# The input's norm and the first layer's attention inputs in one block, weights loaded one block earlier, output stored by quarters, another order in layer 1

**Profile.** One profiled execution on the slowest core, in us unless ns is written; L12 is line 12 of the kernel. 1 busy time (PEld: TensorE's weight loads), 2 busy tenths in 40 slices (PEclk: granted clock), 3 DMA queues, 4 the chain that ended last, 5 costly groups with the idle time before them and its releaser, 6 DMA issues. The chain is left out here.

```text
span 1826.5 us, 19512 instructions
## 1 busy us (share of the span) xinstructions
PE 1686.7 (92%) x6936; PEld 695.3 (38%) x6944; DVE 1314.1 (72%) x1815; ACT 1240.6 (68%) x1607; POOL 107.7 (6%) x151
## 2 busy tenths in 40 slices
PE   5699999999999999997999799997898999897998
PEld 2133333333333333332444366553233333333665
DVE  4677777777777777761433238865999999995997
ACT  2488888888888888885434376344886757762663
POOL 1000111111100111021000100000000000000000
PEclk7799999999999999999899889998999999998999
DMA  3400101010000100001331121120444534441000
GB/s 117 122 6 13 24 13 24 12 24 12 18 18 7 30 1 12 7 1 47 61 69 58 34 60 48 40 41 14 141 153 155 167 133 165 146 156 35 1 1 24
DMA packets 52026, 100.79 MB, mean 55 GB/s; under 512 B 8151, under 2 KB 21558, under 8 KB 51780
## 3 DMA queue, kind: packets, MB, share of 16 engines
q1 hardware_dynamic: 51930, 99.54, 18.7%
HBM read 91.55 MB, written 7.87 MB: 54 GB/s over the span
## 5 line engine op out<-in xcount | busy, mean ns | idle before, releaser
L785 DVE TENSOR_REDUCE best<-quad 128x2 f32<-128x1024 f32 x256 | 309.7, 1221 | 130.4 <-PE quad L575 128.0
L699 ACT ACTIVATE weights<-quad 128x1024 f32<-128x1024 f32 x256 | 255.4, 1027 | 28.9 <-PE quad L600 28.5
L108 PE MATMUL quad<-xn,l_w1s 128*128 128x512 f32 x288 | 150.4, 630 | 11.5 <-DMA l_w2s<-in_F_w 7.1
L2545 ACT ACTIVATE l_hid<-quad,l_w1s 128x512 f32<-128x512 f32 x112 | 74.9, 686 | 98.9 <-PE quad L108 98.2
L617 PE MATMUL quad<-weights,values 128*32 128x512 f32 x1024 | 136.4, 605 | 0.4 <-ACT weights L699 0.4
L2407 PE MATMUL quad<-l_st,ident 128*128 128x512 f32 x256 | 119.4, 594 | 5.8 <-DVE l_st L2611 5.8
L108 PE MATMUL quad<-q,wf 128*128 128x512 f32 x256 | 121.5, 607 | 0.7 <-DVE mk L756 0.3
L2453 PE MATMUL quad<-l_hid,l_w2s 128*128 128x512 f32 x224 | 109.0, 621 | 14.0 <-DVE l_hid L2642 14.0
L108 PE MATMUL quad<-hid,wf 128*128 128x512 f32 x256 | 116.6, 599 | 0.0
L643 ACT ACTIVATE hid<-quad,col 128x512 f32<-128x512 f32 x128 | 84.7, 686 | 21.7 <-PE quad L108 21.5
L108 PE MATMUL quad<-sq_all,mean_w 128*128 128x512 f32 x176 | 95.8, 642 | 1.8 <-ACT sq_all L1334 0.9
(11 more groups left out here) (384 smaller groups left out, 3025.2 us busy)
## 6 DMA issues: line engine op xcount, KB each, us to landing
l_bs<-xd_dram SPq DMA_DIRECT2D x32, 512.0 KB, 5.1
l_c_rows<-xd_dram SPq DMA_DIRECT2D x32, 512.0 KB, 4.9
l_cs<-comb SPq DMA_DIRECT2D x28, 512.0 KB, 4.8
end_cs<-comb SPq DMA_DIRECT2D x32, 256.0 KB, 3.9
l_cs<-comb SPq DMA_DIRECT2D x32, 256.0 KB, 3.4
wf<-in_L_f SPq DMA_DIRECT2D x16, 256.0 KB, 2.7
l_w1s<-in_F_w SPq DMA_DIRECT2D x28, 129.0 KB, 2.1
l_w2s<-in_F_w SPq DMA_DIRECT2D x28, 128.0 KB, 2.2
```

What stands on the lines that cost most here:

```text
L108: last = nc.tensor.matmul(out[:, c:c + BANK], lhsT, rhs[:, c:c + BANK], start=(n == 0), stop=(n == len(pairs) - 1))
L699: nc.scalar.activation(weights[p % BUFS][:, slot, :, :].rearrange("p a t -> p (a t)"), doubles.of("weigh", m, i), ACT.Exp, scale=scale).th ...
L785: nc.vector.tensor_reduce(heads[:, :, slot, qt, c], doubles.of("search", m, i).rearrange("p (a t) -> p a t", a=2), AX.X, ALU.max).then_inc ...
L2545: nc.scalar.activation(hid[j % HIDS][:, f, :], ring.of("hidden", j, f), ACT.Gelu, bias=w1s[p][:, F + f:F + f + 1]).then_inc(hidden_read, 1)
```

**Starting point.**

| quantity | value |
|---|---|
| median of 3 runs | 1824.28 us |
| profiled execution | 1828.21 us |
| its span | 1826.5 us |
| TensorE (PE) busy | 1686.7 us, 92% |
| VectorE (DVE) busy | 1314.1 us, 72% |
| ScalarE (ACT) busy | 1240.6 us, 68% |
| `start` and `attention_inputs` (0 to 54 us): PE busy | 23.32 us |
| `layer_0_branches` (54 to 848 us): PE busy | 776.58 us of 794 |
| most of layer 2 (1252 to 1650 us): PE and DVE busy | 359.29 and 383.31 us of 398 |

**Computes.**

```python
x = L0_attn_x                                       # [4, 512, 128]
for i in range(4):
    xn = _layernorm(x, axis=-1)                     # over the 128 values
    x = x + attn[i](xn) + ffn[i](xn)

# attn[0]: 8 blocks of linear attention with a net, 128 -> 512 -> 128
# ffn[0]:  attention with 16 heads of 8 values over 2 x 1024 tokens, a norm, 8 experts:
qkv = x @ wi.T + bi;  q, k, v = jnp.split(qkv, 3, axis=-1)
attn = jax.nn.softmax(jnp.einsum('bhqd,bhkd->bhqk', q, k) / jnp.sqrt(hd), axis=-1)
o = jnp.einsum('bhqk,bhkd->bhqd', attn, v)
# attn[1]: gated recurrence with 4 heads and 64 slots; ffn[1]: 8 experts, the best two
# attn[2]: selective state space, 256 channels x 16 states; ffn[2]: 14 experts, the best two
# attn[3]: causal attention, one head of 128; ffn[3]: a gated net with values rounded to fp4
```

**Modification.**

- `start` and `attention_inputs` become one block, `inputs`. All of its weights, and the first weights of `layer_0_branches`, are issued right behind the input. q and k are computed by quarters as the norm delivers them. ACT writes the first bf16 part straight from PSUM and the second from the rest; DVE computes the rest from PSUM and the third part, with one instruction each. The values' bias is added by one instruction for each half instead of eight.
- Only the 12 stores of the first half are made in `inputs`. The 12 of the second half are issued by `layer_0_branches`, from buffers (`qs`, `ks` 1 and 2) that it needs only once these stores are over.
- The first weights of layers 1, 2 and 3 are loaded one block earlier: in `layer_0_end` and in the two norms between layers. Layer 1 loads its router ahead of its other weights, and waits for the weights of its queries and keys only where it uses them.
- The plan of layer 1 has other numbers throughout (only a few are shown).
- `finish` is gone: the output is stored by quarters of 512 tokens inside `layer_3_branches`, each as soon as it is complete.

```diff
+        self.ahead = self.sb("ahead", [P, 768])
...
-def residual_norm(core, name):
+def residual_norm(core, name, ahead):
     nc = core.nc
+    norm = QuarterNorm(core, name)
     with nc.Block() as block:
         @block.sync
         def _(sp):
+            ahead.load(sp)
...
+                load_ones(0)
+                for p in range(3):
+                    for i in range(2):
+                        stacks.store(sp, 1, i, p)
+                sp.wait_ge(stacks.stored[1], stacks.all_stored)
+                for n in range(1, BUFS):
+                    load_ones(n)
+                    load_set(n)
...
+    def store(self, sp, h, i, p):
+        rows = self.drams[i][h].rearrange("g j (t d) x -> t (g j) d x", d=HD)
+        for t in range(TERMS):
+            if self.orders[i][t] == p:
+                sp.dma_start(rows[t], self.part[h][i][p]).then_inc(self.stored[h], 16)
...
+def inputs(core, x_in, loads, weights, stacks, full, values, later, w_out, out_dram, out_w):
     nc = core.nc
+    sem = lambda n: core.sem(f"in_{n}")
+    x_landed, built = [sem(f"x_landed{c}") for c in range(QUARTERS)], sem("built")
+    ready, first_done, rest_done, second_done, third_done, v_ready, v_done = (
+        sem(n) for n in ("ready", "first_done", "rest_done", "second_done", "third_done", "v_ready", "v_done"))
+    values_set, w_out_set = sem("values_set"), sem("w_out_set")
+    norm = QuarterNorm(core, "start_norm")
+    slot = lambda c: core.slot[c // 2][c % 2]
+    bank = lambda c, i: norm.banks[c][i]
+    part = lambda c, i, p: stacks.part[c // 2][i][p][:, c % 2 * QUARTER:c % 2 * QUARTER + QUARTER]
+    bias = lambda i: weights.col[:, i:i + 1]
+    with nc.Block() as block:
+        @block.sync
+        def _(sp):
+            for c in range(QUARTERS):
+                sp.dma_start(quarter(core.x, c), quarter(x_in, c)).then_inc(x_landed[c], 16)
+            loads(sp)
+            sp.wait_ge(w_out_set, 1)
+            for j in range(GH):
+                sp.dma_start(w_out[32 * j:32 * j + HD, :, :], out_dram[j]).then_inc(out_w, 16)
+            for p, done in enumerate((first_done, second_done, third_done)):
+                for i in range(2):
+                    sp.wait_ge(done, 2 + i + 1)
+                    stacks.store(sp, 0, i, p)
+            sp.wait_ge(stacks.stored[0], stacks.all_stored)
+        @block.gpsimd
+        def _(pool):
+            link = chained(pool, built)
...
+            nc.gpsimd.memset(w_out[:, :, :], 0.0).then_inc(w_out_set, 1)
+            nc.gpsimd.memset(values[:, :, :, HD:32], 0.0).then_inc(values_set, 1)
+            pool.wait_ge(values_set, 1)
+            nc.gpsimd.memset(values[:, :, :, HD:HD + 1], 1.0).then_inc(values_set, 1)
+        @block.tensor
+        def _(pe):
+            pe.wait_ge(built, 4)
+            def centre(c):
+                pe.wait_ge(x_landed[c], 16)
+                norm.centre(pe, c)
+            def queries_and_keys(c):
+                if c == 0:
+                    pe.wait_ge(weights.qk_landed, 32)
+                pe.wait_ge(norm.scaled, c + 1)
+                for i in range(2):
+                    product(nc, bank(c, i), [(weights.wqk[:, i * D:(i + 1) * D], quarter(core.xn, c))]).then_inc(ready, 1)
+            def attention_values(h):
+                pe.wait_ge(rest_done, 2 * h + 2)
+                for t in range(KT):
+                    last = nc.tensor.matmul(slot(h)[:, t * D:(t + 1) * D], half(core.xn, h)[:, t * P:(t + 1) * P], weights.wv[:, :],
+                                            start=(t % 4 == 0), stop=(t % 4 == 3), skip_group_check=True)
+                last.then_inc(v_ready, 1)
+            centre(0)
+            centre(1)
+            norm.variance(pe, 0)
+            centre(2)
+            norm.variance(pe, 1)
+            centre(3)
+            norm.variance(pe, 2)
+            queries_and_keys(0)
+            norm.variance(pe, 3)
+            queries_and_keys(1)
+            queries_and_keys(2)
+            pe.wait_ge(weights.v_landed, 32)
+            attention_values(0)
+            queries_and_keys(3)
+            attention_values(1)
+        @block.scalar
+        def _(act):
+            act.wait_ge(built, 7)
+            def first(c):
+                if c == 0:
+                    act.wait_ge(weights.qk_landed, 32)
+                for i in range(2):
+                    act.wait_ge(ready, 2 * c + i + 1)
+                    nc.scalar.activation(part(c, i, 0), bank(c, i), ACT.Identity, bias=bias(i)).then_inc(first_done, 1)
+            def second(c):
+                for i in range(2):
+                    act.wait_ge(rest_done, 2 * c + i + 1)
+                    nc.scalar.activation(part(c, i, 1), full[c][i][:, :], ACT.Identity).then_inc(second_done, 1)
+            nc.scalar.preload_act_table_set(LN_EXP)
+            norm.square(act, 0)
+            norm.square(act, 1)
+            norm.inverse_root(act, 0)
+            norm.square(act, 2)
+            norm.inverse_root(act, 1)
+            norm.square(act, 3)
+            norm.inverse_root(act, 2)
+            first(0)
+            norm.inverse_root(act, 3)
+            first(1)
+            second(0)
+            first(2)
+            second(1)
+            first(3)
+            second(2)
+            second(3)
+        @block.vector
+        def _(dve):
+            def rest(c):
+                if c == 0:
+                    dve.wait_ge(weights.qk_landed, 32)
+                for i in range(2):
+                    dve.wait_ge(first_done, 2 * c + i + 1)
+                    nc.vector.scalar_tensor_tensor(out=full[c][i][:, :], in0=bank(c, i), scalar=bias(i), in1=part(c, i, 0),
+                                                   op0=ALU.add, op1=ALU.subtract).then_inc(rest_done, 1)
+            def third(c):
+                for i in range(2):
+                    dve.wait_ge(second_done, 2 * c + i + 1)
+                    nc.vector.tensor_tensor(part(c, i, 2), full[c][i][:, :], part(c, i, 1), ALU.subtract).then_inc(third_done, 1)
+            def attention_values(h):
+                if h == 0:
+                    dve.wait_ge(weights.v_landed, 32)
+                    dve.wait_ge(values_set, 2)
+                dve.wait_ge(v_ready, h + 1)
+                to = later[:, :, :].rearrange("p t (j d) -> p t j d", d=HD) if h else values[:, :, :, 0:HD]
+                nc.vector.tensor_tensor(to, slot(h).rearrange("p (t j d) -> p t j d", j=HEADS, d=HD),
+                                        weights.vb[:, :].rearrange("p (t j d) -> p t j d", t=1, d=HD).to_broadcast([P, KT, HEADS, HD]), ALU.add).then_inc(v_done, 1)
+            norm.scale(dve, 0)
+            norm.scale(dve, 1)
+            norm.scale(dve, 2)
+            rest(0)
+            norm.scale(dve, 3)
+            rest(1)
+            third(0)
+            rest(2)
+            third(1)
+            rest(3)
+            third(2)
+            attention_values(0)
+            third(3)
+            attention_values(1)
...
+                ahead.load(sp)
...
@@ order of layer 1, as numbers by which the instruction streams are sorted @@
-    "raw": ((-1081.249, -1077.137, -1042.271, -1024.881), (-1011.753, -941.228, -773.834, -752.792)),
+    "raw": ((-2104.719, -1972.369, -1855.307, -1847.743), (-1631.308, -1566.970, -1389.342, 155.422)),
-    "q": ((-475.959,), (451.442,)),
+    "q": ((1942.034,), (2140.373,)),
...
-    "A": (704.440, 1365.757),
+    "A": (3452.612, 3850.051),
...
-                sp.dma_start(wt[:, :], a["A1_tok"]).then_inc(landed, 16)
-                sp.dma_start(wq[:, :], a["A1_qk"]).then_inc(landed, 16)
+                routing.load(sp)
...
+                    pe.wait_ge(wq_landed, 16)
...
-                pe.wait_ge(landed, 32)
+                pe.wait_ge(landed, 16)
...
-                for i, w_in in enumerate((a["F3_gate"], a["F3_up"])):
-                    for n, (c, size) in enumerate(FCH):
-                        at = (i * len(FCH) + n) * P
-                        sp.dma_start(raw[0:size, at:at + P], w_in[c:c + size, :]).then_inc(w_landed, 16)
-                sp.dma_start(w[:, :], a["A3_w"]).then_inc(landed, 16)
-                sp.dma_start(col[:, :], a["A3_cols"]).then_inc(landed, 16)
-                sp.dma_start(raw[:, W_IN:W_IN + W_OUT], a["F3_down"]).then_inc(w_landed, 16)
+                for r in range(QUARTERS):
+                    sp.wait_ge(net_joined, r + 1)
+                    sp.dma_start(quarter(out, r), quarter(core.x, r)).then_inc(stored, 16)
+                sp.wait_ge(stored, 16 * QUARTERS)
...
+                def loads(sp):
+                    weights.load(sp, a)
+                    sp.dma_start(wa[:, :], a["L0_att"][0]).then_inc(att_landed, 16)
+                    sp.dma_start(col[:, :, :], a["L0_cols"]).then_inc(cols_landed, 16)
+                inputs(core, a["x"], loads, weights, stacks, full, values, later, w_out, a["F0_out"], out_w)
...
+class Layer1Ahead:
+    def __init__(self, core, a):
```

(244 more changed lines are left out.)

205 lines of the change are left out of this document (49 added, 156 removed).

**Estimate beforehand.** The prediction took idle time at block heads and tails, where engines stand still, as paid in full. Its terms, 23 + 2 + 2.5 + 2.3 + 5.3 + 2.5 + 3 = 41 us less, gave 1784 us, range 1772 to 1798.

**Effect.** New time over old: 0.9727, so faster.

The changed kernel takes 1775.42 us (median of 4 runs) against 1824.78 us (median of 4) for the kernel before: 49.4 us less, ratio 0.9727, 95% interval 0.968 to 0.9775.

What follows compares the result with a forecast made beforehand.

Steps and rivals of the forecast that it cites:

- The start: Input's norm and attention inputs in one block: the next block opens near 31 us instead of near 54, 23 us less.
- the next block's head: Block after the attention inputs: its first matmul no longer waits for its weights, about 2 us more.
- The heads of layers 1 to 3: First matmuls of layers 1, 2 and 3, with loads ahead, wait less: 2.5, 2.3 and 5.3 us.
- The tail: End of the kernel: storing the last quarter of the output alone and at once gives 2.5 us.
- Layer 1's order: Layer 1's new plan, called the unknown: about 18 us of idle at most to win, taken as 3 us.
- the sum: Whole kernel: gains at the start, next head, three layer heads, tail and layer 1's order, 41 us together.

**Why the prediction was right, and where a step failed.**

The prediction was 1784 us, range 1772 to 1798; measured were 1775.42 us, a ratio of 0.9727 (0.968 to 0.9775). The direction and the places were right; the gain was 49.4 us where 41 were forecast. What single edits cost is told below against 1773.18 us, the middle one of the three runs from which the ratio is taken (1773.01 to 1777.66 us).

**The main cause.** Idle time of TensorE, most of it at the heads and tails of blocks, is gone: 139.8 us in the profile before, 98.0 after. With the old two blocks for the input's norm and the attention inputs put back alone, the kernel took 1798.58 us, 25.4 us more: this is the largest single part. With layer 1's old order and the first weights of layers 1 to 3 loaded in their own blocks, both together, it took 1800.36 us, 27.2 us more. The two sum to 52.6 us, the whole gain of 51.6 (1824.78 less 1773.18) within the scatter of some us between runs of one kernel; the shorter tail, 1.8 us in the profile, was not undone alone.

**The start, forecast at 23 us and 2 more at the next block's head.** Held. The stage fell from 53.96 to 29.39 us, and the next block opened at 29.4 where 31 was forecast. VectorE's last step ended at 28.3 us (forecast near 27) and the issue of the last store at 26.2 (near 28); the next block opened 3.2 us behind that store, about the distance seen before (3.3). The reasons held too: with the second half's 12 stores back in the block, the next one opened 9.2 us later, and with the weights issued behind the third quarter of the norm, 7.3 us later. What the work by quarters and the shorter steps of VectorE give by themselves was not measured. One reason was missing: TensorE's work here was taken as 23 us, as before, and took 19.5, as the granted clock rose from 0.75 to 0.99. The 2 us at the next head came out as 1.35: the idle time there fell by 2.6, and TensorE's busy time in that stage rose by 1.3.

**The heads of layers 1 to 3, forecast at 2.5, 2.3 and 5.3 us.** The first matmuls moved up by 3.3, 2.7 and 5.7 us. With these weights loaded in their own blocks, the router's eighth again, the kernel took 1788.92 us, 15.7 us more where 10.1 were forecast. Of these, 12.6 us are the first matmuls, which came 3.5, 3.0 and 6.2 us later.

**The tail, forecast at 2.5 us.** From the last addition to the end it went from 5.4 to 3.6 us, 1.8 less.

**Layer 1's order, forecast at 3 us from its idle time.** With the old order put back, layer 1 was 6.9 us longer: 4.6 us of idle time (11.7 us against 7.2) and 2.3 us of busy time. In the whole the order is worth nothing measurable while the weights come early (1776.09 against 1773.18 us, with runs that overlap), and up to 11.4 us while they come late (1800.36 against 1788.92 us, of which the profiles show 7.4 in layer 1).

**The step that failed** is that the sum counted idle time alone, and said of layer 1 that "about 18 us of idle is all that an order could win". The idle time that went is 41.8 us in the two profiles, and that it equals the sum is in part luck: at the start it was 20.7 us where 23 were forecast, in layer 1 it was 7.7 where 5.5 were. TensorE's busy time fell by another 13.3 us for the same matmuls, since it had 2.4 GHz for more of them: 3.9 us at the start, 7.8 in layer 1 (granted clock 0.92 before, 0.96 after), 4.3 in the two norms, less a net 2.7 lost in the other stages. The mean granted clock was 0.959 to 0.970 in 21 runs of the kernel before and 0.973 to 0.976 in the three runs of the changed one named above, so this isn't chance in one trace. Its size in one trace is less certain, as stages with the same code differ by some us from trace to trace.

The windows view of layer 1 before shows a stretch at 1.2 GHz (window, us, busy of PE, PEld, DVE, ACT, POOL, clock, DMA share, GB/s; 0.50 is 1.2 GHz): 32 matmuls on four columns each run from 1058.47 to about 1063, and from 1061 to 1074 TensorE, busy throughout, has 1.2 GHz.

```profile
1058.00:1062.00 4.00, 4.00 (x31) 3.92 (x30) 2.94 (x4) 3.81 (x6) 0.00 (x0) 0.86 0.52 112
1062.00:1066.00 4.00, 4.00 (x13) 3.45 (x13) 1.39 (x3) 3.58 (x3) 0.00 (x0) 0.50 0.58 172
1066.00:1070.00 4.00, 4.00 (x6) 1.33 (x5) 1.29 (x2) 1.57 (x3) 0.00 (x0) 0.50 0.04 11
1070.00:1074.00 4.00, 4.00 (x6) 1.42 (x5) 0.68 (x1) 1.47 (x3) 0.00 (x0) 0.50 0.00 0
```

And after, where the first such batch (1030.18 to 1033.89) is followed by none, and the second (from 1042.43) by some 3 us:

```profile
1030.00:1034.00 4.00, 4.00 (x34) 3.85 (x34) 2.06 (x4) 3.66 (x4) 0.00 (x0) 1.00 0.87 146
1034.00:1042.00 8.00, 8.00 (x27) 4.97 (x27) 2.79 (x2) 7.13 (x7) 0.00 (x0) 1.00 0.40 69
1042.00:1046.00 4.00, 4.00 (x35) 3.76 (x33) 3.07 (x4) 4.00 (x6) 0.00 (x0) 0.99 0.39 131
1046.00:1050.00 4.00, 4.00 (x10) 2.62 (x10) 1.90 (x3) 1.94 (x5) 0.00 (x0) 0.58 0.11 39
```

What exactly decides the length of such a stretch stays open, and with it why the order is worth more with late weights than with early ones. Layer 1's own length doesn't say it: it was 217.3 us with both parts old, 209.6 and 209.8 with one old, and 202.6 with both new. Part of it may be chance: the two stages of layer 0 ahead of layer 1, with the same code, took 5.0 us more in the trace with both parts old than in the one with the late weights alone.

The Trainium skill, "TensorE: Matmul & The Clock Gate", section "What's actually happening", says that the number of matmuls at the low clock varies from run to run of the same kernel, and that the penalty of this ramp is under 1% of a typical kernel's span. With the first the traces agree: layer 3, the same code, took 137.62 us at a granted clock of 0.97 in one and 134.62 us at 1.00 in another. The second they don't bear out for the low clock as a whole: a mean granted clock of 0.960 between 1.2 and 2.4 GHz leaves about 8% of the span of before at 1.2 GHz, and 0.975 about 5% of the one after (an estimate from the two profiles, TensorE's idle time included). The busy time that the change won back, 13.3 us, is 0.7% of the span before, and still a quarter of the 55.1 us by which the spans differ.

**What to carry to other kernels.**

Where blocks follow one another, read each block's first matmul and its releaser and take its wait in full: waits of 5, 3 and 6 us at the heads of three layers came back in full when the loads were put back. Issue a block's first weights one block early, in the order of their first use, and move stores that nobody needs soon behind the boundary; with 12 such stores put back, the next block opened 9.2 us later. Beside the idle time, count the busy time at the lower clock: a change that closes gaps can gain more than the gaps.

**What the runs showed of the hardware, not expected.**

- The granted clock fell to 1.2 GHz while the trace shows TensorE busy throughout. In eight traces, twelve of sixteen batches of 32 matmuls on four columns (3.6 to 5.3 us each) ran into 3 to 14 us at 1.2 GHz, which began in the batch or within 1 us of its end. Widened to 128 columns the batch took 3.73 us instead of 3.63, and neither of its two was followed by a fall, where one of two was in the run with the same order and thin batches. That the few columns are the cause is not shown.
- The same code can differ by one such stretch. Layer 3 with its store, its weights ahead, took 134.6 to 134.7 us at clock 1.00 in four traces and 137.6 us at 0.97 in two, the changed kernel's among them.
- With the first weights issued only once the norm's third quarter was scaled, TensorE stood 1.9 us from the last issue that it needed, at 15.21 us, to the first matmul, at 17.10. The Trainium skill, "DMA: Bandwidth & Descriptors", section "Anatomy of one DMA — SWDGE (gpsimd) path", gives about 2.0 us as a DMA's fixed cost, for another issue path; the trace has nearly the same for this one.
